# One-pass transposes of sums and maxima, statistics of y on ScalarE, the first image normalised on VectorE, the values' bias folded into the output bias, and new orders on every engine

### What is the reference?

```
x_norm = group_norm(y); q, k, v = split(qkv_w @ x_norm + qkv_b)
attn   = softmax(q k^T / 4) v                    # per head
z      = group_norm(out_w @ attn + out_b)
h1, g  = split(mlp1_w @ z);  out = y + mlp2_w @ (silu(h1) * g)
```

### Which lines change?

- **Transposes.** `turn_maxima` turns one padded tile of 128 by 128 (16 columns used; the tile is zeroed once at the start by DVE) by one transpose in place of two; ACT's read of it has 16 rows of 128 in place of 8 of 256. `turn_sums` makes four 128 by 128 transposes of `sums` in place of four ordinary matmuls with 4 columns, and DVE's `invert` picks the 16 columns it needs.
- **Statistics of y.** `y_statistics` and `means` of the first group norm leave DVE. ACT's `read_y` becomes two passes over the PSUM bank: Square and Copy, each with an accumulated sum per channel. `variance` has three DVE instructions that read PSUM; scale and shift are made on POOL (`first_coefficients`, four instructions) in place of POOL, DVE, DVE, DVE.
- **Image 0** is normalised on DVE (`normalise_first`) in place of POOL.
- **Values' bias.** It is no longer added to the values; a small PE step (`turn_bias`) multiplies it with the output weights, and ACT adds it to the output bias once (`sum_biases`). `read_v` becomes a copy; for images 0 to 3 it is made by ACT (`read_early_v`), for 4 to 7 by DVE. One DMA less.
- **Start.** DVE adds the bias to all six windows of the first half, POOL to those of the second. `fac` is loaded from ACT's DMA queue. `WARM_UP` is 5.
- **Orders.** The lists of PE, ACT, DVE and POOL are written anew. On PE, `project_qk(0)` stands before `upsample(11)` and `upsample(12)` instead of after them, and `project_v(i)`, `project_qk(i)` stand earlier in the attention; on ACT four of the six fills come before the first `leaky` (three before); on SP `stack(6)` comes before `rows(4)`, `stack(7)` after `rows(5)` and `store(0)`.

```diff
-DVE_WINDOWS = [(0, 0), (1, 0), (2, 0), (4, 0)]
-POOL_WINDOWS = [(3, 0), (5, 0)] + [(t, 1) for t in range(NWIN)]
+DVE_WINDOWS = [(t, 0) for t in range(NWIN)]
+POOL_WINDOWS = [(t, 1) for t in range(NWIN)]
-WARM_UP = 4
+WARM_UP = 5
...
-            pool.dma_start(fac[:, :], factors).then_inc(fac_in, 16)
+            act.dma_start(fac[:, :], factors).then_inc(fac_in, 16)
...
+            def first_coefficients(n):
+                s = slice(*GN_BATCHES[n])
+                pool.wait_ge(vec_in, 16)
+                pool.wait_ge(gn_read, n + 1)
+                chain(pool.tensor_tensor(rstd[:, s], ve[:, s], half_neg[:, s], ALU.pow))
+                chain(pool.tensor_scalar(scale1[:, s], rstd[:, s], g1w, 0.0, ALU.mult, ALU.add))
+                chain(pool.tensor_tensor(shift_t[:, s], gs[:, s, 0], scale1[:, s], ALU.mult))
+                pool.tensor_scalar(shift1[:, s], shift_t[:, s], -1.0, g1b, ALU.mult, ALU.add).then_inc(gn_ready, 1)
...
             def read_y(b):
                 act.wait_ge(down_done, b + 1)
-                act.activation(y[:, b, :], down_bank(b), ACT.Copy).then_inc(y_ready, 1)
+                act.activation(y_squares[:, b % 2, :], down_bank(b), ACT.Square, scale=1.0 / D,
+                               accum_out=mv[:, b, 1:2]).then_inc(y_ready, 1)
+                act.activation(y[:, b, :], down_bank(b), ACT.Copy, accum_out=mv[:, b, 0:1]).then_inc(y_ready, 1)
...
+            def read_early_v(i):
+                act.wait_ge(v_done, i + 1)
+                act.activation(values(i), px[:, 0, :][:, 0:2 * C].rearrange("p (c a g d) -> p c a g d", c=2, a=2, d=D), ACT.Copy).then_inc(v_ready, 1)
+            def sum_biases():
...
+                act.wait_ge(bias_turned, 1)
+                act.activation(out_bias[:, :], po[:, 0, 0:1], ACT.Identity, bias=bo).then_inc(out_bias_ready, 1)
...
             def turn_maxima(i):
                 pe.wait_ge(max_read, HEADS * (i + 1))
-                for c in range(2):
-                    mm = pe.transpose(pm[0:HEADS, 1, c * 128:(c + 1) * 128], neg_max[:, i % 2, c, :], ident_s[:, :])
-                mm.then_inc(turn_done, 1)
+                pe.transpose(pm[:, 1, 0:128], neg_max[:, i % 2, :], ident_s[:, :]).then_inc(turn_done, 1)
...
             def turn_sums(i):
...
                 for c in range(2):
                     for half in range(2):
-                        a = c * HEADS + half
-                        mm = pe.matmul(po[:, 0, a:a + HEADS - 1:2], sums[:, half, c * 128:(c + 1) * 128],
-                                       ident_s[:, D - D * half::32], start=True, stop=True)
+                        a = (2 * c + half) * 128
+                        mm = pe.transpose(po[:, 0, a:a + 128], sums[:, half, c * 128:(c + 1) * 128], ident_s[:, :])
...
+            def turn_bias():
...
+                for half in range(2):
+                    mm = pe.matmul(po[:, 0, 0:1], wo_s[:, half, :], bv_rows[:, half:half + 1], start=(half == 0), stop=(half == 1))
...
             def variance(n):
...
-                read_means(n)
...
-                chain(dve.tensor_tensor(sq_d[:, s], gs[:, s, 0], gs[:, s, 0], ALU.mult))
-                chain(dve.tensor_tensor(sq_d[:, s], gs[:, s, 1], sq_d[:, s], ALU.subtract))
-                dve.tensor_scalar(ve[:, s], sq_d[:, s], EPS, None, ALU.add).then_inc(gn_var, 1)
...
+                chain(dve.tensor_scalar(gs[:, s, 0], both[:, :, 0], 1.0 / N, None, ALU.mult))
+                chain(dve.scalar_tensor_tensor(out=sq_d[:, s], in0=both[:, :, 0], scalar=-1.0 / N, in1=gs[:, s, 0],
+                                               op0=ALU.mult, op1=ALU.mult))
+                dve.scalar_tensor_tensor(out=ve[:, s], in0=both[:, :, 1], scalar=EPS, in1=sq_d[:, s],
+                                         op0=ALU.add, op1=ALU.add).then_inc(gn_read, 1)
+            def normalise_first():
+                dve.wait_ge(gn_ready, 1)
+                dve.tensor_scalar(xn[:, 0, :], y[:, 0, :], scale1[:, 0:1], shift1[:, 0:1], ALU.mult, ALU.add).then_inc(xn0_made, 1)
+                dve.tensor_scalar(xn_hi[:, 0, :], y[:, 0, :], scale1[:, 0:1], shift1[:, 0:1], ALU.mult, ALU.add).then_inc(xn0_made, 1)
+                dve.wait_ge(xn0_made, 2)
+                dve.tensor_tensor(xn_lo[:, 0, :], xn[:, 0, :], xn_hi[:, 0, :].bitcast(F32), ALU.subtract).then_inc(xn0_made, 1)
```

More of the change, by code:

```diff
@@ L71 @@
 MLP_RING = 2
+ACT_VALUES = 4
 GN1_BATCHES = [(0, 1), (1, 4), (4, 8)]
@@ L416, in _ @@
             constants()
-            for j in range(0, 5):
+            for j in range(0, 3):
                 add_bias(j)
             split_wqk()
+            add_bias(3)
+            split_w1()
+            first_coefficients(0)
+            add_bias(4)
             add_bias(5)
[L421 to L426, removed]
+            first_coefficients(1)
             for j in range(1, 4):
                 normalise(j)
-            rsqrt(2)
+            first_coefficients(2)
             for j in range(4, 8):
@@ L868, in _ @@
             downsample(3)
+            project_qk(0)
             upsample(11)
+            group_means(1)
             upsample(12)
-            project_qk(0)
-            group_means(1)
-            for j in range(13, 16):
-                upsample(j)
+            upsample(13)
             project_v(0)
+            upsample(14)
+            upsample(15)
             downsample(4)
-            downsample(5)
+            project_qk(1)
             maxima(0, 0, 0)
@@ L881, in _ @@
             maxima(0, 1, 1)
-            project_qk(1)
-            downsample(6)
+            downsample(5)
             maxima(0, 2, 0)
@@ L898, in _ @@
             maxima(0, 7, 1)
+            project_v(2)
+            turn_bias()
             maxima(1, 0, 0)
@@ L905, in _ @@
             maxima(1, 2, 1)
-            project_v(2)
+            group_means(2)
             maxima(1, 3, 0)
@@ L1040, in _ @@
             weigh(2, 1, 1)
+            scores(3, 0, 0)
+            scores(3, 0, 1)
+            scores(3, 1, 0)
+            scores(3, 1, 1)
+            maxima(4, 3, 0)
+            maxima(4, 3, 1)
+            turn_sums(2)
+            maxima(4, 4, 0)
+            maxima(4, 4, 1)
+            project_qk(7)
             maxima(4, 5, 0)
-            scores(3, 2, 0)
-            scores(3, 2, 1)
-            project_v(6)
+            turn_inverse(2)
             maxima(4, 5, 1)
@@ L1062, in _ @@
             up_project(0, 0, 1)
+            up_project(0, 1, 0)
+            project_v(7)
             scores(3, 6, 0)
             scores(3, 6, 1)
-            up_project(0, 1, 0)
-            project_out(2)
+            scores(3, 7, 0)
+            scores(3, 7, 1)
+            up_project(0, 1, 1)
+            turn_maxima(4)
+            weigh(3, 0, 0)
+            weigh(3, 0, 1)
+            weigh(3, 1, 0)
+            weigh(3, 1, 1)
             maxima(5, 1, 0)
@@ L1070, in _ @@
             maxima(5, 2, 1)
-            scores(3, 7, 0)
-            scores(3, 7, 1)
-            project_qk(7)
-            weigh(3, 0, 0)
-            weigh(3, 0, 1)
-            weigh(3, 1, 0)
-            weigh(3, 1, 1)
+            up_project(1, 0, 0)
+            up_project(1, 0, 1)
+            down_project(0, 0)
             maxima(5, 3, 0)
+            down_project(0, 1)
+            turn_sums(3)
             maxima(5, 3, 1)
             maxima(5, 4, 0)
+            maxima(5, 4, 1)
+            up_project(1, 1, 0)
+            up_project(1, 1, 1)
+            turn_inverse(3)
             scores(4, 0, 0)
@@ L1288, in _ @@
             up_project(12, 0, 0)
+            group_means(7)
             up_project(12, 0, 1)
+            down_project(11, 0)
+            down_project(11, 1)
             up_project(12, 1, 0)
@@ L1504, in _ @@
-            coefficients(2)
-            read_v(3)
+            for j in range(3, 8):
+                reduce_max(1, j)
+            reduce_max(2, 0)
+            reduce_max(2, 1)
+            low_parts(4)
+            reduce_max(2, 2)
+            reduce_max(2, 3)
+            invert(0)
+            reduce_max(2, 4)
+            read_v(4)
+            reduce_max(2, 5)
             reduce_max(2, 6)
+            normalise(0)
             reduce_max(2, 7)
-            invert(0)
-            normalise(0)
+            low_parts(5)
@@ L1659 @@
         vecs[:, j] = a(v)
+    for h in range(HEADS):
+        row = 32 * (h % HALF) + D * (h // HALF)
+        vecs[row:row + D, 8 + h // HALF] = b[2 * C + h * D:2 * C + (h + 1) * D]
     arrays = {
```

745 lines of the change are left out of this document (362 added, 383 removed).

### Where does the old version spend its time?

How to read it: one execution, slowest core, us unless ns; L and a number is a source line. 1 busy time by engine, 2 the same in 40 slices (tenths; PEclk the granted TensorE clock), 3 DMA queues, 4 the chain that set the end, 5 groups by cost and what they waited for, 6 DMA issues and landing times.

```text
span 162.1 us, 3214 instructions
## 1 busy us (share of the span) xinstructions
PE 153.3 (95%) x1160; PEld 125.0 (77%) x1160; DVE 100.2 (62%) x223; ACT 89.6 (55%) x160; POOL 58.0 (36%) x107
## 2 busy tenths in 40 slices
PE   7699999999799997999999999999999999999993
PEld 5245786699477776798697999689699698799991
DVE  0750585547999864798487788776947155254331
ACT  8859764523217577576566872345675477424120
POOL 7079985580002075040670000490000671704400
PEclk9999999999999999999999999999999999999999
DMA  3999100424360070600702424100000000001010
GB/s 95 247 395 343 47 4 0 117 77 131 100 165 0 2 194 9 184 11 6 189 8 76 126 70 128 35 2 2 6 0 34 32 4 0 32 0 36 0 65 32
DMA packets 11407, 12.17 MB, mean 75 GB/s; under 512 B 1456, under 2 KB 9584, under 8 KB 11392
## 3 DMA queue, kind: packets, MB, share of 16 engines
q1 hardware_dynamic: 11360, 11.94, 25.3%
q0 software_dynamic: 32, 0.04, 0.3%
HBM read 4.56 MB, written 1.05 MB: 35 GB/s over the span
## 4 chain that ended last, share of the span: by engine, by line
PE 78%; DMA 7%; DVE 6%; SPq 4%; issue 2%; POOL 1%; ACT 1%; DVEq 0%; ACTq 0%; POOLq 0%
PE ps L754 9%; PE po L778 9%; PE pm L728 9%; PE px L849 7%; PE ps L664 5%; SPq L288 4%; PE po L804 4%; PE po L790 3%; PE pm L691 3%; PE pf L664 3%; PE pf L650 3%; DMA k_stack<-qk_parts 3%; PE pf L651 3%; PE pf L652 3%; DVE neg_max L1407 3%; DMA fac<-in_factors 2%
## 5 line engine op out<-in xcount | busy, mean ns | idle before, releaser
L1407 DVE TENSOR_REDUCE neg_max<-pm 128x2 f32<-128x512 f32 x64 | 42.3, 685 | 12.7 <-PE pm L728 12.4
L474 ACT ACTIVATE up_t<-ps 128x512 f32<-128x512 f32 x64 | 36.1, 593 | 16.0 <-PE ps L754 8.6
L728 PE MATMUL pm<-k_stack,q_stack 127*128 127x256 f32 x128 | 28.5, 308 | 2.2 <-DMA k_stack<-qk_parts 1.1
L754 PE MATMUL ps<-q_stack,k_stack 128*128 128x256 f32 x128 | 27.1, 305 | 0.5 <-ACT up_t L474 0.2
L728 PEld LDWEIGHTS pm<-k_stack,q_stack 127*128 127x128 f32 x128 | 19.6, 189 | 7.0 <-issue 2.3
L754 PEld LDWEIGHTS ps<-q_stack,k_stack 128*128 128x128 f32 x128 | 19.4, 189 | 3.5 <-issue 1.2
L359 POOL TENSOR_TENSOR sq<-gs 128x2 f32<-128x2 f32 (+1 forms) x5 | 1.0, 193 | 53.0 <-DVE gs L1362 53.0
L778 PE MATMUL po<-up_t,v_aug 128*32 128x256 f32 x256 | 16.7, 384 | 0.3 <-DVE gs L1362 0.3
L849 PE MATMUL px<-win,w_s 128*128 128x256 f32 x56 | 15.5, 387 | 0.0
L650 PE MATMUL pf<-xm_hi,w_hi 128*128 128x256 f32 x44 | 13.9, 315 | 0.0
L652 PE MATMUL pf<-xm_hi,w_lo 128*128 128x256 f32 x44 | 12.4, 281 | 0.0
(11 more groups left out here) (117 smaller groups left out, 319.3 us busy)
## 6 DMA issues: line engine op xcount, KB each, us to landing
win<-in_xw SPq DMA_DIRECT2D x12, 256.0 KB, 6.7
q_stack<-qk_parts SPq DMA_DIRECT2D x24, 128.0 KB, 2.4
k_stack<-qk_parts SPq DMA_DIRECT2D x24, 128.0 KB, 2.7
out<-win SPq DMA_DIRECT2D x8, 128.0 KB, 1.7
w_s<-in_w SPq DMA_DIRECT2D x1, 512.0 KB, 5.4
w_s<-in_w SPq DMA_DIRECT2D x1, 256.0 KB, 5.9
wqk_s<-in_wqk SPq DMA_DIRECT2D x1, 128.0 KB, 5.5
wo_s<-in_wo SPq DMA_DIRECT2D x1, 128.0 KB, 4.8
```

What stands on the lines that cost most here:

```text
L474: act.activation(probs[:, h // HALF, h % HALF, :, :].rearrange("p c n -> p (c n)"), ps[:, h % 2, :], ACT.Exp, scale=D ** -0.5).then_inc(pr ...
L728: return pe.matmul(pm[:, h % 2, c * N:(c + 1) * N], stack_rows(q_stack, i, slice(0, TOP))[:, h, c * 128:(c + 1) * 128], stack_rows(k_stack ...
L754: return pe.matmul(ps[:, h % 2, c * N:(c + 1) * N], stack_rows(k_stack, i, slice(0, TOP + 1))[:, h, c * 128:(c + 1) * 128], stack_rows(q_s ...
L1407: dve.tensor_reduce(neg_max[:, i % 2, :, h], pm[:, h % 2, :].rearrange("p (c n) -> p c n", c=2), AX.X, ALU.max, negate=True).then_inc(max_ ...
```

### How fast was the old version?

| what | value |
|---|---|
| median of 3 runs | 162.49 us |
| the profiled execution: its time | 163.85 us |
| the profiled execution: span from the first to the last instruction | 162.1 us |
| PE busy / PE weight loads busy | 153.3 us / 125.0 us |
| DVE / ACT / POOL busy | 100.2 / 89.6 / 58.0 us |

### What happened to the run time?

New time over old: 0.960, so faster.

The changed kernel takes 156.11 us (median of 4 runs, 155.44 to 157.62) where the kernel before takes 162.67 beside it: a ratio of 0.960 [0.954, 0.965]. On a second chip it took 157.33 against 162.86: 0.966 [0.960, 0.971]. The forecast was 154.6. The profiled execution took 155.82 with a span of 154.0; the span forecast was 154.2. By medians 6.6 us go (162.67 to 156.11) where 7.9 were forecast; the spans of the two profiled executions are 8.1 apart, because that of the kernel before was 1.2 us over its median and that of the changed kernel 0.3 under.

A forecast was written before the change was run, and what follows sets the result against it. PE was taken to set the pace on the whole, waiting for DVE in the attention's first images. 3.3 (PE work) + 3.6 (DVE's relief) + 1.0 (front) = 7.9 us off 162.49 gives 154.6 us, range 150.0 to 159.8.

The forecast's parts named there:

- PE work: Transposes on PE: turn_sums and turn_maxima shorter, turn_bias added; net 3.3 us less, nearly all counting, 2.8 from below.
- the hole: From 40 to 63.2 us PE had 15.6 us of work in 23.2 us, so 7.6 us in which it was held up.
- the front: Start up to project_qk(0): PE gets there at 24.4 instead of 27.08, a lead of 1.0 us; ends -1.5 and +2.0.
- rival E: Transposes of sums take two records each, 8 x 0.88 instead of 8 x 0.44: 158.1 us; A and E together 0.24.
- DVE's relief: From 34.6 to 63.2 us DVE loses 4.1 us of work; 3.6 counted as time, from below 0, from above 7.6.
- Rival B: The new order closes the whole hole, all 7.6 us: 150.6 us, down to 149.6; chance 0.10.
- The half speed at the start: First four upsample records took 3.78 us, the next four 1.82; the 1.96 us could go, but was not summed.
- ACT's second pass: read_y's added Square pass: 0.38 to 1.15 us more for each image, hidden, so taken as 0.
- C: Slower: Square not in ACT's loaded table, each read_y switching there and back, 20.5 us in all; 167 at 60%; chance 0.03.
- F: Slower: PE's clock falls at the transposes of sums, 1.96 us once for each image: 170.3 us; chance 0.01.
- D: The orders lose later, from 80 to 100 us where PE is full, what they win early: 162.5 us; chance 0.05.
- A: Only PE's own 3.3 us goes; front and first images stay held by chains moved, not shortened: 159.2; with E 0.24.

The follow-up runs named there:

- experiment 9: Kernel before with the statistics of images 4 to 7 left out, all lists keeping their order: 162.70 us against 162.62, ratio 1.002.
- experiment 2: Kernel before with only the one-pass transposes of sums and maxima, every list in its old order: 161.76 us, ratio 0.993.
- experiment 10: Kernel before with both the one-pass transposes and the statistics of images 4 to 7 left out, old order: median 162.13 us, ratio 0.984.
- experiment 3: Changed kernel with the old turn_sums of four ordinary matmuls: 159.55 us, ratio 0.980, against 157.33 for the changed kernel on the same chip.
- experiment 5: Experiment 4's kernel with seven idle pairs of bn_stats and bn_aggr put on DVE among the reductions of images 0 to 2: 155.17 us, ratio 0.957.
- experiment 11: Experiment 4's kernel with downsample(5), (6) and (7) one pair of heads earlier on PE, as before the change: 156.48 us, ratio 0.965.
- Experiment 4: Changed kernel with POOL reordered: last two window biases before image 0's scale and shift, split_w1 after image 3 is normalised: 153.40 us, ratio 0.943.
- experiment 6: Experiment 4's kernel with four warm-up matmuls in place of five: 153.88 us, ratio 0.947.
- experiment 8: Experiment 4's kernel with three of six fills moved to POOL, and rows(4) put ahead of stack(6) on SP: 152.32 us, ratio 0.937.

### Why the prediction came out as it did

By the spans of the two profiles the change is worth 8.1 us, 7.9 were forecast, but the terms are not those of the sum: 2.9 of PE work, 4.8 of the hole, -0.9 at the front, and some 1 us less of PE idle time after `maxima(3, 0)` (5.0 before, 4.0 now), which the sum did not have. Idle time is the stretch less counts times the durations of the chain, as in the prediction.

Of the 4.8, 1.4 is a slow transfer that only one of the four profiles of the old order has. PE in the kernel before, and in experiment 9:

```profile
61.69 0.38 PE L798 MATMUL po<-ident_s,inv_wide 128*128 128x128 f32 x2
63.21 0.51 PE L728 MATMUL pm<-k_stack,q_stack 127*128 127x256 f32 x2 [1.14 <-DMA k_stack<-qk_parts]
...
61.16 0.38 PE L799 MATMUL po<-ident_s,inv_wide 128*128 128x128 f32 x2
61.29 0.48 PE L729 MATMUL pm<-k_stack,q_stack 127*128 127x256 f32 x2
```

The last transfer of `stack(3)` was issued 31.8 us after `project_qk(0)` in both; it took 4.29 us in the first and less than 3 in the second. `maxima(3, 0)` follows `turn_inverse` by 1.52 us in the profile before and by 0.13 or 0.14 in experiments 2, 9 and 10, which all have the old order. Without the 1.4 the hole gave 3.4 and the spans would be 6.7 apart, which fits the 6.6 of the medians. So the nearness of 8.1 to the forecast's 7.9 is largely luck.

- **PE's work, 3.3 forecast: about right, 2.9.** `turn_sums` is four records in 0.47 (0.44 forecast from `turn_inverse`; rival E is out), and `turn_bias` cost 0.58 once, not 0.4: 8 x 0.32 + 0.9 - 0.58. "Nearly all of it counts" holds for the new order only: experiment 3 gives 3.0 for `turn_sums`, experiment 2 gives 1.1 for both in the old one. The prediction took this term as free of the orders; it is not.
- **DVE's relief, 3.6 forecast: about the right size by luck, the wrong cause.** This is the step that failed: "DVE's relief turns into time as long as PE, with 7.6 us of reserve, keeps up." PE's idle time from 42.6 to 60 us, which ends before `maxima(3, 0)`, is 2.7 us where before it was 7.5 from 40 to 63.2, so the hole gave 4.8, or 3.4 without the slow transfer. But 2.8 us of relief by themselves give 0 (experiment 9), and 4.2 put back cost 1.5 to 1.7 (experiment 5), while one piece of the order is worth 3.0 (experiment 11). The 34.6 to 63.2 us of the earlier trace rows were read as one stretch in which DVE paces; up to 40 PE was full, and later PE's own list let no lead of DVE's last. What closes the hole is largely PE's order: `downsample` needs no DVE, and laid between pairs of maxima it fills PE while DVE reduces. The low bound, "the row of maxima and the stacks set this stage anyway", is nearer to what the old order shows (1.9 us of waits for the row in experiment 2). Rival B had named the new order as what closes the hole: its mechanism is the one that experiment 11 bears out, its size, all 7.6, is not.
- **The front, 1.0 forecast: -0.9, the term that was mis-sized.** PE's list ran as worked out: it was ready for `project_qk(0)` at 24.1 (24.4 forecast). But `xn_lo` was 2.15 us late, so the lead is 27.08 - 26.24 - 1.72 = -0.9 (against the other three profiles of the old front, 26.19 to 26.56, -1.4 to -1.8). The mechanism was named for the low end: the instruction takes 1.35 beside POOL, as the table product of the earlier trace rows did. That row, at the very same pair of engines, was the nearest one, and the sum took the other. What the prediction did not see is that scale and shift stand behind `split_w1` on POOL. Experiment 4 gives 2.3 us back, and 23.90 for `project_qk(0)`. The Trainium skill's rule on the port that GpSimd and DVE share (Perfetto Trace Analysis, Optimizing Scalar/DVE Operations) agrees with that pair: 0.41 and 1.35 us for one instruction.
- **The half speed at the start, 1.96 us, left out of the sum:** gone in the profile, 3.78 against 1.98, but not by the earlier `fac` or the fifth matmul (experiment 6); the cause is open. And 1.2 us of it came back as a wait for `up_t`, behind ACT's fills. It was right to leave it out: with 2.76 in place of 1.98 the changed kernel reaches `project_qk(0)` no later (26.21 and 26.24), since image 0 isn't ready sooner.
- **ACT's second pass, 0 forecast: right.** One image costs two passes of 0.38 to 0.41 and two reads of the accumulator of 0.19 to 0.24, some 0.85 more than one Copy, inside the bounds, and no wait of PE's for y shows.
- **`rows(4)`, "0.5 us goes once" if the cover is short:** it was short by 0.5 us in the profile, though not in every execution; experiment 8 takes it back.
- **Rivals.** C is out: two table loads. F is out: the granted clock is 1.00 with 56 transposes in the run; where it did fall, in experiment 3, PE had been idle. So the rule of the Trainium skill (TensorE: Matmul & The Clock Gate, Part 4: PE-mode transpose) shows no price here. D is out: the last `down_project` matmuls begin at 149.78 in place of 157.79, 8.0 us sooner. A, by its mechanism, had a part of the truth: `normalise_first` beside POOL lost what the front gained.

Still open: how much each other move of the orders gives, and what the three `read_v` that left DVE (1.3 us, all in the hole) are worth by themselves; neither was tried apart, and the new order was not tried without the other changes. In experiments 5 and 11, and of the kernel before, some runs had a clock of 0.987 to 0.990 too, and the profiles of these kernels show no long wait for `xn_lo`; no execution with the lower clock was profiled there, so what lowers it isn't shown.

### What carries over to other kernels?

Before an engine's relief is counted, look in each stretch of a few us at whether it was the bound just there: the same 2.8 us were worth nothing where the weight loads filled the stretch. Where one engine feeds another through a ring of two banks, spread the feeder's other work between the items of the ring: three steps moved by one place were worth 3.0 us, more than all the work that the transposes saved in the old order. A saving on a full engine is time only if the order lets its next input come sooner as well, so test it in the order in which it is to run. And read a row that a sum rests on in a second execution: here 1.4 us of the profile before was one slow transfer.

### What did the runs show of the hardware?

- A DVE tensor_scalar of 128 by 256 took 0.41 us with POOL idle and 1.35 beside two POOL tensor_tensor instructions. It looks like standing still until POOL's instruction is through, not like running slower. In the kernel before a tensor_tensor of 1 element per partition took 1.50 us and ended 0.02 after POOL's, where three elements took 0.16 with POOL idle:

```profile
20.95 1.50 DVE L1368 TENSOR_TENSOR sq_d<-gs 128x1 f32<-128x1 f32 x1
20.08 2.35 POOL L331 TENSOR_TENSOR w_lo<-w_s,w_hi 128x1024 fp32r<-128x1024 f32 x1
...
28.39 0.16 DVE L1368 TENSOR_TENSOR sq_d<-gs 128x3 f32<-128x3 f32 x1
```

- An accumulated sum on ACT is an instruction of its own, 0.19 to 0.24 us for each pass.
- After a PE idle time of 2.16 us the granted clock fell in one profiled execution (0.66 over 5 us) and after 2.15 stayed at 1.00 in another; a kernel whose runs fall into two groups some 1.7 us apart can have its cause there, and taking the wait away made the groups one.
- The first four records of `upsample` took 1.98 us in one execution of the changed kernel and 2.76 in another. The last transfer of `stack(3)`, issued at the same place of the same order, took 4.29 us once and less than 3 another time.
